# Layer one's routing: tiles 0-3 inside the first attention's second batch, tiles 4-7 in layer two's order

## The chip, the cores and the metric

The kernel runs on one core of one Trainium2 chip. The core has four engines with queues of their own: TensorE (PE in the rows: matrix products and 128x128 transposes, PEld its weight loads), VectorE (DVE), ScalarE (ACT) and GpSimd (POOL). A fifth queue, SyncE (SP), here only issues transfers. An engine works through its queue in order; an instruction that waits on a semaphore holds up everything queued behind it. The metric is device time in microseconds (us) for one execution.

## The reference

Four layers work on x, 1024 tokens of 256 numbers. Each adds to x what it computes from the layernormed x:

```python
x = x + attn_a(_layernorm(x), ...)   # plain attention, 2 batches of 512 tokens
x = x + ffn(_layernorm(x), ...)      # "layer one" of the feed-forward
x = x + attn_b(_layernorm(x), ...)   # 16 heads, window of 128 tokens
x = x + ffn(_layernorm(x), ...)      # "layer two", same weights

def _moe_block(x2d, wg_router, w_gate, w_up, w_down, ws_gate, ws_up, ws_down):
    scores = jax.nn.softmax(x2d @ wg_router.T, axis=-1)      # 32 experts
    topk_w, topk_idx = jax.lax.top_k(scores, TOP_K)          # 6 for each token
    topk_w = topk_w / (jnp.sum(topk_w, axis=-1, keepdims=True) + 1e-20)
    pos = jnp.cumsum(oh, axis=0) - 1                         # place of a token in its expert
    ...
    valid = pos_in_e < C                                     # at most C = 384 tokens per expert
    ...                                                      # experts: silu(x wg) * (x wu) wd
    sh = jax.nn.silu(x2d @ ws_gate) * (x2d @ ws_up) @ ws_down
    return y + sh
```

A token's place in an expert is its number among all tokens that chose it, so the places of tokens 512 to 1023 need the choices of tokens 0 to 511.

## The kernel before

The 1024 tokens lie in eight tiles of 128 (`x_tok`, one token per partition). A feed-forward layer has three parts. **Routing** of a group of tiles: VectorE normalises the tiles into `xn`; TensorE turns them (transposes into PSUM); ScalarE rounds them into `xT_hi` and VectorE subtracts to get the rest, `xT_lo` (products of fp32 numbers are made of three products of such halves, `matmul3`, L331-L337); TensorE makes the logits; VectorE finds six experts for each token (`choosing`, L1427-L1477, with one exponential on ScalarE in it); TensorE counts, with small bf16 products, how many earlier tokens chose each expert (`count_earlier`); VectorE turns counts into slot numbers (`placing`, L1479-L1501). For each tile and each of its six choices GpSimd then issues one **scatter**, an indirect DMA that writes 128 rows of `xn` into `token_rows` in DRAM (L1942). All 48 scatters of the layer must land (`sent`) before SyncE loads the rows of the first expert. **The shared expert**: three blocks of 128 hidden units by two halves of tokens, u = 0 to 5; for each u, gate and up products on TensorE, silu on ScalarE, `gated_by_up` on VectorE, rounding on ScalarE, `rest_of_hidden` on VectorE, down products on TensorE. **The experts**: 32 of them, one after the other, bound by TensorE.

The counter `s["routed"]` of a layer goes up by four for each group: logits read (LOGITS, 1), choices known (PICKS, 2), gates written (GATES, 3), slot numbers written (PLACES, 4).

The first attention runs its two batches of four tiles as a loop of two rounds on TensorE, ScalarE and VectorE (`attention_a_pe`, `_act`, `_dve`). TensorE's order in a round: turn, Q and K products, values, four scores, four transposes of probabilities, context, output. VectorE's: `xT_lo`, copies of the values, then maxima and probabilities in turn, then the layernorm of the next four tiles (in the second round that is already layer one's norm of tiles 0-3), then the output added to x.

Layer one's routing stands behind the attention, in two halves of four tiles (`route_pe`, and the `layer == 0` branches of `ffn_act` and `ffn_dve`). Logits come transposed: 6 products of 128x512, a copy to SBUF, 4 transposes back. VectorE's order: `xT_lo` of tiles 0-3, the start of the norm of tiles 4-7, choosing for 0-3, a weight split, placing for 0-3, the rest of the norm, then all of it for tiles 4-7, then the list of over-full experts, then the shared expert. Layer two already does its routing in three groups, the first two of them amid the second attention, and there the logits come token by token (`logits_by_token`: the tokens are the stationary side, 6 products of 32 columns per tile). Its last two tiles are routed between the pieces of the shared expert: up-projection 0, turning, logits, then the hidden tiles 0 and 1 between the choosing and the placing.

SyncE loads the second attention's weights (4 MB, `w_qkv_b`) once x is finished (`a["x"]` at 4, L510), into a part of SBUF that also holds the raw router weights. GpSimd clears a buffer (`zeroed`) between the two halves of the scatters.

## Time and profile before

| what | us |
|---|---|
| three timed runs | 930.48, 934.45, 936.87; median 934.45 |
| the profiled execution | 937.53 |
| its span, first to last instruction | 935.5 |
| busy: TensorE / VectorE / ScalarE / GpSimd | 774.7 / 568.9 / 471.8 / 404.4 |

Mean granted TensorE clock in the profile: 0.907. The profiled execution is one run of its own, and 2.0 us of it lie around the span. In the rows below a line number (L...) is one of the kernel before; times count from the start of the span; a timeline row names the start, the duration, the engine, the line, the operation with its output and inputs, and how long the engine was idle before it and what ended that. Consecutive equal rows are merged (x8: eight of them).

### The profile page before, as it was taken

The numbers are of one execution on the slowest core, as the hardware profiler recorded it, in microseconds if no ns is written. First come the engines' busy times: TensorE is split into PE (matmuls) and PEld (weight loads), VectorE is DVE, ScalarE is ACT, GpSimd is POOL, SyncE is SP. The second block draws the span as 40 slices with busy tenths as digits, with TensorE's granted clock in tenths as the row PEclk, the third lists the DMA queues.
The fourth block names the chain that finished last, engine by engine and source line by source line (L and its number), as shares of the span: only waits on it lengthen the run. The fifth ranks groups of instructions, "written<-read, shape, count | busy, mean of one in ns | idle before, by whom it ended". The sixth has DMA issues, their size and how long they took to land.

```text
span 935.5 us, 15069 instructions
## 1 busy us (share of the span) xinstructions
PE 774.7 (83%) x4460; PEld 657.6 (70%) x4460; DVE 568.9 (61%) x1952; ACT 471.8 (50%) x1359; POOL 404.4 (43%) x323
## 2 busy tenths in 40 slices
PE   3887475599999717679899998989888989999954
PEld 3464264599999615558788877778776789999943
DVE  4524664366666165588795977976776666665512
ACT  2222132366666223566575666665564356666621
POOL 2100377478777503232230313312274727767750
PEclk9898678699999756899999999999999999999965
DMA  9940634699998520000000000000043479999854
GB/s 356 426 166 22 256 138 163 212 241 240 251 241 211 101 94 0 1 2 1 1 1 1 1 1 1 1 1 1 14 152 112 151 223 254 238 245 236 185 106 151
DMA packets 74304, 121.64 MB, mean 130 GB/s; under 512 B 14467, under 2 KB 51059, under 8 KB 72307
## 3 DMA queue, kind: packets, MB, share of 16 engines
q1 hardware_dynamic: 48240, 90.07, 28.2%
q0 software_dynamic: 23472, 27.18, 15.0%
q10 hardware_dynamic: 2515, 3.46, 1.2%
q8 instruction: 36, 0.59, 0.2%
q14 instruction: 41, 0.34, 0.1%
HBM read 73.72 MB, written 51.51 MB: 134 GB/s over the span
## 4 chain that ended last, share of the span: by engine, by line
PE 55%; DVE 18%; issue 9%; ACT 5%; DMA 5%; POOL 4%; ACTq 1%; SPq 1%; DVEq 0%; POOLq 0%
PE bank L335 8%; PE bank L337 8%; PE bank L336 8%; PE bank L779 6%; PE bank L781 6%; POOL token_rows L1942 4%; PE bank L918 3%; PE bank L743 3%; PE bank L953 3%; DVE over L1793 2%; PE bank L584 2%; DVE over L1761 2%; PE bank L942 2%; DMA over<-in_w_down 2%; DVE over L1755 2%
## 5 line engine op out<-in xcount | busy, mean ns | idle before, releaser
L335 PE MATMUL bank<-halves 128*112 128x256 f32 (+4 forms) x438 | 143.4, 327 | 8.2 <-DVE halves L1675 5.5
L1942 POOL DMA_INDIRECT token_rows<-xn,slot_ids x96 | 95.8, 998 | 109.7 <-issue 97.0
L336 PE MATMUL bank<-halves 128*112 128x256 f32 (+4 forms) x438 | 130.5, 298 | 0.0
L337 PE MATMUL bank<-halves 128*112 128x256 f32 (+4 forms) x438 | 130.3, 297 | 0.0
L335 PEld LDWEIGHTS bank<-halves 128*112 128x112 f32 (+1 forms) x438 | 84.6, 193 | 13.6 <-DVE halves L1670 6.7
L1257 ACT ACTIVATE over<-bank 128x128 f32<-128x128 f32 x192 | 50.6, 278 | 78.6 <-PE bank L337 78.6
L1634 DVE TENSOR_TENSOR x_tok<-x_tok,bank 112x256 f32<-112x256 f32 x64 | 26.9, 420 | 101.5 <-ACT x_tok L1133 94.9
L336 PEld LDWEIGHTS bank<-halves 128*112 128x112 f32 (+1 forms) x438 | 84.6, 193 | 3.5
L337 PEld LDWEIGHTS bank<-halves 128*112 128x112 f32 (+1 forms) x438 | 84.7, 193 | 1.1
L2025 POOL TENSOR_TENSOR over<-over 128x512 f32<-128x512 f32 x16 | 20.6, 1285 | 148.4 <-DVE over L1761 148.4
L2025 POOL TENSOR_TENSOR xn<-over 128x512 f32<-128x512 f32 x32 | 41.4, 1292 | 87.8 <-DVE over L1761 81.7
L1143 ACT ACTIVATE over<-bank,over 128x256 f32<-128x256 f32 x128 | 53.8, 472 | 48.9 <-PE bank L781 48.9
L1280 ACT ACTIVATE over<-over,nb,rqs 128x256 f32<-128x256 f32 (+1 forms) x128 | 72.6, 578 | 10.8 <-DVE nb L1781 10.8
L1775 DVE CUSTOM_DVE_ANT_0 over<-bank,mask 128x256 f32<-128x256 f32 (+1 forms) x128 | 45.5, 384 | 37.2 <-issue 37.2
L335 PE MATMUL bank<-halves,xT_hi 128*128 128x512 f32 (+1 forms) x128 | 56.9, 445 | 10.4 <-DVE over L1761 4.5
L953 PE MATMUL bank<-w_out_b_sb,over 128*128 128x256 f32 x256 | 64.9, 380 | 0.0
L918 PE MATMUL bank<-over 128*128 128x128 f32 x448 | 62.7, 285 | 2.1 <-DVE nb L1781 1.4
L1958 POOL DMA_INDIRECT slot_rows<-over,row_ids x32 | 54.3, 1696 | 22.1 <-ACT over L1143 13.0
L918 PEld LDWEIGHTS bank<-over 128*128 128x128 f32 x448 | 59.1, 198 | 6.0 <-DVE nb L1781 3.0
L1133 ACT ACTIVATE x_tok<-bank 128x512 f32<-128x512 f32 x64 | 38.3, 599 | 46.0 <-PE bank L337 39.2
L1958 POOL DMA_INDIRECT sums_even<-over,row_ids x32 | 51.1, 1595 | 23.4 <-issue 16.0
L1958 POOL DMA_INDIRECT expert_out<-over,row_ids x32 | 52.7, 1646 | 17.2 <-ACT over L1143 7.1
(266 smaller groups left out, 2058.6 us busy)
## 6 DMA issues: line engine op xcount, KB each, us to landing
over<-token_rows SPq DMA_DIRECT2D x64, 296.0 KB, 4.2
raw<-in_w_gate_up SPq DMA_DIRECT2D x44, 352.0 KB, 5.0
token_rows<-over SPq DMA_DIRECT2D x12, 1184.0 KB, 18.9
over<-in_w_gate_up SPq DMA_DIRECT2D x20, 352.0 KB, 5.2
over<-in_w_qkv_b SPq DMA_DIRECT2D x1, 4096.0 KB, 12.2
raw<-in_w_down SPq DMA_DIRECT2D x44, 88.0 KB
raw<-in_w_down SPq DMA_DIRECT2D x44, 64.0 KB
raw<-in_w_shared SPq DMA_DIRECT2D x6, 384.0 KB, 5.5
```

What stands on the lines that cost most here:

```text
L335: nc.tensor.matmul(out, hi, rhs_lo, start=start, stop=False)
L336: nc.tensor.matmul(out, lo, rhs_hi, start=False, stop=False)
L337: return nc.tensor.matmul(out, hi, rhs_hi, start=False, stop=stop)
L779: nc.tensor.matmul(bank[6 + par][:, of], h_sb[0:F_MAIN, par, x], w[0:F_MAIN, 0:D], start=True, stop=False)
L781: last = nc.tensor.matmul(bank[6 + par][:, of], h_sb[0:F_MAIN, par, x], w[0:F_MAIN, D:2 * D], start=False, stop=True)
L918: last = nc.tensor.matmul(bank[5 + n % 2][:, (2 * h + k) * P:(2 * h + k + 1) * P], qT[:, t % 2, 2 * g + h, :], kT[:, (t - 1 + k) % 3, g, : ...
L953: last = nc.tensor.matmul(bank[4][:, 0:D], encT[:, h, :], w_out_b_sb[:, h, :], start=h == 0, stop=h == NQ - 1)
L1143: nc.scalar.activation(rows_out[:, e % OUTS, m, :], bank[6 + par][:, m * D:(m + 1) * D], ACT.Copy, scale=gates[:, e, m:m + 1]).then_inc(s[ ...
L1280: last = nc.scalar.activation(p_b[:, n % 2, h, keys], s_b[:, n % 2, h, keys], ACT.Exp, bias=nb[:, n % 4, h:h + 1], scale=rqs[:, t % 2, 2 * ...
L1942: nc.gpsimd.indirect_dma_start(out=token_rows, out_offset=bass.IndirectOffsetOnAxis(ap=slot_ids[:, i, k:k + 1], axis=0), in_=xn[:, xn_tile ...
L1958: nc.gpsimd.indirect_dma_start(out=sums[par], out_offset=bass.IndirectOffsetOnAxis(ap=row_ids[:, e, m:m + 1], axis=0), in_=rows_out[:, e % ...
L2025: nc.gpsimd.tensor_tensor(roped[PLACE[c]], by_twos(rope_a[:, c % 2]), by_twos(rope_b[:, c % 2]), ALU.add).then_inc(bb["rot"], 1)
```

## The change

The two-round loops become written-out rounds, so that the second can differ. `xT_hi` and `xT_lo` of the second batch now lie in the upper half of their tiles, since the lower half takes tiles 0-3 for layer one. In the second round:

- VectorE normalises tiles 0-3 behind `xT_lo`, subtracts for them, and then does their choosing and placing between the maxima and probabilities and behind them; it splits shared weight 0 ahead of the last additions to x.
- TensorE puts the turning, the logits (token by token) and the counting of tiles 0-3 between its products; the values come in two pieces, between and behind the scores.
- ScalarE rounds tiles 0-3 behind the Q and K copies and does the exponential behind the second softmax exponential. Shared weights 0 and 1 are rounded at the end of the attention.

Behind the attention, tiles 4-7 go through layer two's code: up-projection 0, turning, logits token by token, hidden tiles 0 and 1 between choosing and placing; then hidden tile 2, the list of over-full experts and the rest. The routing tiles of the first group have a place of their own (`first_route`), where SyncE's weight load will go, so that load waits for their slot numbers as well. GpSimd's clearing between the halves waits for x rather than for `routed`.

```diff
+        first_route, _ = part(DC * P, 6, BT, E)
...
             sp.wait_ge(a["x"], 2 * BATCHES)
+            sp.wait_ge(f[0]["routed"], PLACES)
             sp.dma_start(w_raw_b, w_qkv_b.rearrange("p c n -> p (c n)")).then_inc(wb_loaded, 16)
...
         def attention_a_pe(pe):
-            with pe.Fori(0, BATCHES) as b:
+            for b in range(BATCHES):
...
+                if b == 0:
+                    values(0)
+                    values(1)
+                    pe.wait_ge(a["qk"], 2 * DC * b + 2 * DC)
+                    for q in range(BT):
+                        scores(q)
+                else:
+                    pe.wait_ge(a["x"], 2)
+                    pe.wait_ge(a["xn"], BT * (BATCHES + 1))
+                    turn_four(pe, s, 0, 6)
+                    pe.wait_ge(a["qk"], 2 * DC * b + 2 * DC)
+                    scores(0)
+                    scores(1)
+                    pe.wait_ge(const_loaded, 64)
+                    pe.wait_ge(a["wlo"], 2)
+                    pe.wait_ge(s["xhi"], DC)
+                    pe.wait_ge(s["xlo"], DC)
+                    logits_by_token(pe, s, 0)
+                    values(1)
+                    scores(2)
+                    scores(3)
+                    pe.wait_ge(s["routed"], LOGITS)
+                    values(0)
                 for q in range(BT):
                     probs_transposed(q)
                 pe.wait_ge(a["pt"], BT * b + BT)
                 pe.wait_ge(a["v"], 2 * b + 2)
+                if b:
+                    count_earlier(pe, s, 0)
...
                 pe.wait_ge(a["ctx"], DC * b + DC)
+                if b:
+                    pe.wait_ge(s["counted"], 1)
...
         def ffn_pe(pe, layer):
...
             if layer == 0:
-                up(0, 0)
-                count_earlier(pe, s, 1)
+                pe.wait_ge(a["x"], 2 * BATCHES)
             else:
                 pe.wait_ge(bb["x"], TILES)
-                up(0, 0)
-                pe.wait_ge(s["xn"], 4)
+            up(0, 0)
+            pe.wait_ge(s["xn"], 4)
+            if layer == 0:
+                turn_four(pe, s, 1, 2)
+            else:
                 turn_pair(pe, s, 2)
-                pe.wait_ge(s["xhi"], DC + 2)
-                pe.wait_ge(s["xlo"], DC + 2)
-                logits_by_token(pe, s, 2)
+            pe.wait_ge(s["xhi"], DC + 2)
+            pe.wait_ge(s["xlo"], DC + 2)
+            logits_by_token(pe, s, s.last)
             for u in range(1, 2 * SHT):
                 up(u // 2, u % 2)
-                if layer and u == 2:
-                    pe.wait_ge(s["routed"], LOGITS + 2 * PLACES)
+                if u == 2:
+                    pe.wait_ge(s["routed"], LOGITS + PLACES * s.last)
                 down((u - 1) // 2, (u - 1) % 2)
-                if layer and u == 1:
-                    count_earlier(pe, s, 2)
+                if u == 1:
+                    count_earlier(pe, s, s.last)
...
         def attention_a_act(act):
+                if b:
+                    round_four(act, s, 0, 6)
...
                 for q in range(1, BT):
                     exponentials(q)
+                    if b and q == 1:
+                        route_exponentials(act, s, 0)
                     copy_probs(q - 1)
...
+            shared_weights_act(act, s, 0)
+            shared_weights_act(act, s, 1)
...
         def attention_a_dve(dve):
-                maximum(0)
-                for q in range(1, BT):
-                    maximum(q)
-                    probabilities(q - 1)
-                probabilities(BT - 1)
-
-                normalise(steps, BT - BT * b, a["xn"])
+                if b == 0:
...
+                else:
+                    dve.wait_ge(a["x"], 2)
+                    normalise(steps, 0, a["xn"])
+                    rest_of_four(dve, s, 0, 6)
+                    choice, places = choosing(dve, s, steps, 0), placing(dve, s, steps, 0)
+                    maximum(0)
+                    maximum(1)
+                    some(choice, 2)
+                    probabilities(0)
+                    keep_values(0, 1)
+                    maximum(2)
+                    probabilities(1)
+                    keep_values(1, 0)
+                    maximum(3)
+                    some(choice, 7)
+                    probabilities(2)
+                    some(choice, 9)
+                    probabilities(3)
+                    finish(choice)
+                    finish(places)
+                    shared_weights_dve(s, 0)
...
         def ffn_dve(dve, layer, between=None):
+            first, n = s.groups[s.last]
             if layer == 0:
-                split_tokens(0)
                 dve.wait_ge(a["x"], 2 * BATCHES)
-                second = normalising(steps, BT, s["xn"], place=0)
-                for _ in range(2 * BT + 4):
-                    next(second)
-                finish(choosing(dve, s, steps, 0))
-                shared_weights_dve(s, 0)
-                finish(placing(dve, s, steps, 0))
-                finish(second)
-                split_tokens(1)
-                finish(choosing(dve, s, steps, 1))
-                finish(placing(dve, s, steps, 1))
...
+            normalise(steps, first, s["xn"], place=xn_tile(first), n=n)
+            if layer == 0:
+                shared_weights_dve(s, 1)
+            gated_by_up(0)
+            if layer == 0:
+                rest_of_four(dve, s, 1, 2)
+            else:
                 rest_of_pair(dve, s, 2)
...
+            choice = choosing(dve, s, steps, s.last)
+            some(choice, 2)
+            rest_of_hidden(0)
+            finish(choice)
+            gated_by_up(1)
+            rest_of_hidden(1)
+            finish(placing(dve, s, steps, s.last))
+            gated_by_up(2)
+            rest_of_hidden(2)
...
                     else:
-                        pool.wait_ge(s["routed"], 1)
+                        pool.wait_ge(a["x"], 2 * BATCHES)
```

`some(ops, n)` runs the next n instructions of such a list and `finish(ops)` the rest. `turn_four` is four tiles' transposes (8), `round_four` ScalarE's two roundings, `rest_of_four` VectorE's two subtractions.

## Rows read from the trace of the kernel before

**Rows 1.** Busy time in a stretch: length, each engine's busy us (instructions), PEclk, DMA share, GB/s

```profile
162.00:170.00 8.00, 0.00 (x0) 0.00 (x0) 0.00 (x0) 0.00 (x0) 6.46 (x8) 0.50 0.29 114
```

**Rows 2.** The chain that ended last, at the first expert: start us, us, what

```profile
167.71 2.48 DMA token_rows<-xn,slot_ids
...
174.41 1.12 PE bank L743 x4
```

**Rows 3.** GpSimd's timeline (start us, us, line, operation, idle before): the scatters, 48 such rows

```profile
106.09 1.15 POOL L1942 DMA_INDIRECT token_rows<-xn,slot_ids  x1 [60.68 <-issue]
...
137.59 0.97 POOL L1942 DMA_INDIRECT token_rows<-xn,slot_ids  x1 [0.16 <-issue]
...
167.71 0.97 POOL L1942 DMA_INDIRECT token_rows<-xn,slot_ids  x1 [0.30 <-issue]
```

**Rows 4.** VectorE's timeline: last addition to x, and both halves' slot numbers

```profile
91.12 0.69 DVE L1405 TENSOR_TENSOR x_tok<-x_tok,bank 128x512 f32 x1 [0.97 <-PE bank L590]
...
104.87 0.18 DVE L1500 SCALAR_TENSOR_TENSOR slot_ids<-top,over 128x24 uint32<-128x24 f32 x1
...
124.02 0.18 DVE L1500 SCALAR_TENSOR_TENSOR slot_ids<-top,over 128x24 uint32<-128x24 f32 x1
```

**Rows 5.** TensorE's timeline: scores, context, four tiles turned, next product, counting

```profile
64.33 7.03 PE L563 MATMUL bank<-over 128*128 128x512 f32 x16
...
76.51 9.95 PE L584 MATMUL bank<-over 128*128 128x512 f32 x16 [0.69 <-ACT over L1037]
...
90.80 1.04 PE L641 MATMUL bank<-identity,xn 128*128 128x128 f32 x8
93.50 0.47 PE L335 MATMUL bank<-xT_lo,wr_hi 128*128 128x512 f32 x1 [1.66 <-DVE xT_lo L1516]
...
101.05 0.45 PE L603 MATMUL bank<-picked,before 128*128 128x32 bf16 x10 [4.57 <-DVE picked L1463]
```

**Rows 6.** VectorE's timeline, first attention's second batch

```profile
54.46 1.29 DVE L1373 TENSOR_TENSOR xT_lo<-bank,xT_hi 128x512 fp32r<-128x512 f32 x2 [0.27 <-ACT xT_hi L1022]
...
71.39 0.69 DVE L1382 TENSOR_REDUCE mx<-bank 128x1 f32<-128x512 f32 x1 [0.24 <-PE bank L563]
...
74.48 0.49 DVE L1391 TENSOR_SCALAR over<-over,rl 128x512 f32<-128x512 f32 x1
...
79.11 1.38 DVE L313 TENSOR_SCALAR xn<-x_tok,mean_var,row_rstd 128x256 f32 x4
```

**Rows 7.** TensorE's timeline, layer two: first of 12 logits products, product after them

```profile
722.01 0.25 PE L335 MATMUL bank<-wr_lo,xT_hi 128*128 128x32 f32 x1 [1.50 <-DVE xT_lo L1425]
...
723.34 0.48 PE L335 MATMUL bank<-xT_lo,halves 128*128 128x512 f32 x1
```

**Rows 8.** VectorE's timeline, choosing for tiles 0-3: first rest step, last steps, split behind

```profile
97.51 0.29 DVE L1440 TENSOR_REDUCE small<-over 128x4 f32<-128x128 f32 x1 [0.37 <-ACT over L1059]
...
100.70 0.29 DVE L1463 TENSOR_TENSOR picked<-over 128x128 bf16<-128x128 f32 x1
...
102.31 0.95 DVE L1417 TENSOR_TENSOR halves<-raw,halves 128x768 fp32r<-128x768 f32 x1
```

**Rows 9.** VectorE's timeline: placing begins; a hidden tile's second instruction

```profile
122.10 0.28 DVE L1486 SCALAR_TENSOR_TENSOR over<-bank,over 128x128 f32<-128x128 f32 x1
...
129.16 0.69 DVE L1533 TENSOR_TENSOR halves<-over,halves 128x512 fp32r<-128x512 f32 x1 [0.70 <-ACT halves L1101]
```

**Rows 10.** VectorE's timeline, layer two: last addition to x; last slot numbers

```profile
714.86 0.41 DVE L1744 TENSOR_TENSOR x_tok<-x_tok,bank 128x256 f32<-128x256 f32 x1
...
731.67 0.17 DVE L1500 SCALAR_TENSOR_TENSOR slot_ids<-top,over 128x12 uint32<-128x12 f32 x1
```

**Rows 11.** SyncE's queue, layer two: the store of x for the sums

```profile
752.59 0.38 SPq L452 DMA_DIRECT2D sums_even<-x_tok  x1
```

**Rows 12.** Busy time in two more stretches, columns as in rows 1

```profile
91.80:168.70 76.90, 40.89 (x197) 31.57 (x196) 40.28 (x147) 17.32 (x30) 48.41 (x50) 0.75 0.50 184
120.00:128.00 8.00, 3.15 (x43) 2.09 (x42) 7.38 (x37) 0.00 (x0) 6.00 (x7) 0.91 0.32 116
```

More of the change, by code:

```diff
@@ L574, in probs_transposed @@
                     last.then_inc(a["pt_mm"], 1)
-                for q in range(BT):
-                    scores(q)
+                if b == 0:
[21 more added lines that the diff above has]
+                    values(0)
                 for q in range(BT):
@@ L594, in attention_a_pe, with turn_four @@
                         last.then_inc(a["o_mm"], 1)
+        def turn_four(pe, s, k, first_bank):
+            first, n = s.groups[k]
+            for c in range(DC):
+                for i in range(n):
+                    last = nc.tensor.transpose(bank[first_bank + c][:, i * P:(i + 1) * P],
+                                               xn[:, xn_tile(first + i), c * P:(c + 1) * P], identity[:, :])
+                last.then_inc(s["xnT"], 1)
         def count_earlier(pe, s, k):
@@ L673, in up @@
                 if u == 1 and layer == 0:
[L674 removed]
+                    pe.wait_ge(s["counted"], 1)
                 if u >= 2:
@@ L1095, in ffn_act @@
                 nc.scalar.activation(gated[:, h, :], bank[4 + 3 * h][:, :], ACT.Silu).then_inc(s["silu"], 1)
-                if layer and u == 0:
+                if u == 0 and layer:
                     round_pair(act, s, 2)
+                elif u == 0:
+                    round_four(act, s, 1, 2)
                 act.wait_ge(s["hid"], s.earlier["hid"] + u + 1)
@@ L1101, in ffn_act @@
                 nc.scalar.activation(h_hi[:, h, :], hid[:, h, :], ACT.Copy).then_inc(s["hhi"], 1)
-                if layer and u == 0:
-                    exponentials(2)
+                if u == 0:
+                    route_exponentials(act, s, s.last)
                 if h == 0 and 1 <= j < SHT - 1:
@@ L1361, in attention_a_dve @@
             dve.wait_ge(x_loaded, 32)
-            normalise(Steps(dve, a["step"]), 0, a["xn"])
+            steps = Steps(dve, a["step"])
+            normalise(steps, 0, a["xn"])
             dve.wait_ge(a["whi"], 1)
@@ L1405, in attention_a_dve, with some, finish, rest_of_four @@
                     nc.vector.tensor_tensor(xt, xt, split(bank[6 + k][:, :], 2), ALU.add).then_inc(a["x"], 1)
-                assert steps.n == STEPS_A, steps.n
+        def some(ops, n):
+            for _ in range(n):
+                next(ops, None)
+        def finish(ops):
+            for _ in ops:
+                pass
+        def rest_of_four(dve, s, k, first_bank):
+            first, n = s.groups[k]
+            tok = slice(first * P, (first + n) * P)
+            for c in range(DC):
+                dve.wait_ge(s["xhi"], DC * k + c + 1)
+                nc.vector.tensor_tensor(xT_lo[:, c, tok], bank[first_bank + c][:, :], xT_hi[:, c, tok].bitcast(F32),
+                                        ALU.subtract).then_inc(s["xlo"], 1)
         def add_sums(dve, layer, b):
@@ L1594, in ffn_dve @@
             nc.vector.memset(turn[:, :], 0.0).then_inc(s["routed"], 1)
-            if layer == 0:
-                shared_weights_dve(s, 1)
-            for u in range(3 * layer, 2 * SHT):
+            for u in range(3, 2 * SHT):
                 gated_by_up(u)
@@ L1721, in split_weights_b @@
                                         ALU.subtract).then_inc(bb["wlo"], 1)
-        def some(ops, n):
-            for _ in range(n):
-                next(ops, None)
         def attention_b_dve(dve):
```

132 lines of the change are left out of this document (42 added, 90 removed).

## The prediction

> **What bounds the kernel now.** I read the busy time of each engine over short stretches first, then the chain that ended last, then each engine's timeline around the first feed-forward layer. Just before the experts start, from 162 to 170 us, TensorE, VectorE and ScalarE do nothing and GpSimd issues eight scatters [rows 1]. The chain says what they wait for: the last scatter's data move from 167.71 for 2.48 us, and behind the load of the rows that it completes, the expert transposes on the path run at 174.41 [rows 2]. So what sets the start of the experts is the end of 48 scatters, one per token tile and choice. They run without a gap from 106.09 to 168.7; the second 24 take 137.59 to 168.7 = 31.1 us, one per 1.30 us, against 0.97 us that a row shows as busy [rows 3]. Their inputs come from VectorE: the slot numbers of tiles 0-3 are there at 105.05 and those of tiles 4-7 at 124.20, both after x itself is finished, at 91.12 + 0.69 = 91.81 [rows 4]. The second slot numbers are 14 us early, since GpSimd is still at the first half. From the start of the first scatter to the experts nothing but GpSimd's queue counts: 62.6 us.
>
> The change takes the first half's routing out of this stretch. The question is therefore when each half's slot numbers come now, and whether GpSimd is free by then.
>
> **The second batch of the first attention.** Before, its TensorE order ends with 2.9 us of values (up to 64.33) and 7.03 us of scores (16 records, to 71.2), and the context products start at 76.51 [rows 5]. Added in it:
> - Normalising tiles 0-3 moves from behind the probabilities, where it runs from 74.9 to 79.11 + 1.38 = 80.5, so 5.6 us [rows 6], to behind xT_lo, which ends at 55.75 [rows 6]. It ends at 61.4, just when the Q and K products end (64.33 less 2.9). These products hide it; without them it would cost 5.6.
> - TensorE turns four tiles (8 transposes, 1.04 us by the same eight at 90.80 [rows 5]) and does 24 small logits products. The nearest rows are the 12 of layer two, 722.01 to 723.34, so 0.111 us each at full clock and 2.7 us for 24 [rows 7]. Both are on the engine's path, and the last products of the batch end 3.7 later, at 75.0 with a short wait for Q and K.
> - VectorE now copies the last values, with those products behind it, before the last maximum. That maximum starts at 76.0 where it started at 71.39 [rows 6], and ends at 76.8 with its negation. Then come 7 choosing steps, one probability (0.16 + 0.49), 9 choosing steps and another probability; the 16 steps take 97.51 to 100.99 = 3.5 us [rows 8], so it is 81.6. Before, that one ended at 74.48 + 0.49 = 74.97 [rows 6]. So 6.6 us of delay go through VectorE, and 3.7 of them would be there on TensorE alone.
> - Ten counting products before the context, 0.45 [rows 5], make 7.0; with the rounding above I take 6.9. The bounds are 3.8 (all of choosing finds idle time) and 11.3 (all of 97.51 to 105.05, choosing, a split of shared weights and placing, is exposed on top of the 3.8). The value is nearer the lower one, as the order in the code puts 3.5 us of choosing ahead of the last two probabilities and the rest behind them, beside TensorE's 10 us of context.
>
> Context and output products are left as they were. TensorE is idle before the context already, and the new idle (76 to 83) is only longer, so I cost no further clock loss there. x is then ready at 91.81 + 6.9 = 98.7. The first half's slot numbers come at 83.5 (context start) + 2.1 for placing (122.10 to 124.20 [rows 4, 9]) = 85.6, against 105.05. The 24 scatters can start at 86.6 (1.04 between number and scatter, from 105.05 to 106.09 [rows 3, 4]) and end at 117.7. The splits of shared weight 0 stand before the last addition to x on VectorE; they wait for ScalarE, which does them behind its last context copy while TensorE makes the output products, so I cost them at nothing; uncovered they are 0.95 [rows 8].
>
> **The last four tiles, after x.** In order on the chain: normalising 5.6 [rows 6]; turning, rounding and subtracting 2.7, from 90.80 to the next product at 93.50 [rows 5]; 24 logits products 2.7 at full clock; two choosing steps of 0.29, as the last but one in rows 8 are, 0.6; the rest of the first hidden tile 0.69, which now stands between them; the rest of choosing 4.8 (97.51 to 102.31, when a split starts behind it [rows 8]); the second hidden tile's two instructions 2.1 (0.69 each and 0.70 between them for ScalarE [rows 9]); placing 2.1; handoffs 0.4, an estimate. That is 21.7. By the window rows, TensorE's granted clock is at its lower level, 0.50 or 1.2 GHz, in a stretch where it does nothing [rows 1]; here it will have done some 1 us of work between the first up-projection and the logits, so I double the logits: 24.4 us after x, at 98.7 + 24.4 = 123.1. From below, layer two does the same order with two tiles in 715.27 to 731.84 = 16.6 us [rows 10]; from above, today's order takes 91.81 to 124.20 = 32.4. I take 24.4 because each of its terms is a row of this stage. Other moved pieces cost nothing: the first up-projection and the split of shared weight 1 lie beside normalising and turning; the extra switches of ScalarE's function table lie in its waits, as in layer two's same order; SyncE's big weight load waits for x anyway, since the new wait ahead of it (slot numbers, 85.6) is over by then, and queued behind it are only a shared weight and the experts' weights, which nothing needs before the second slot numbers. GpSimd's wait for x (98.7) before its small memset stands behind the first 24 scatters (117.7) and is met.
>
> **Sum.** Second half: 123.1 + 1.0 + 31.1 = 155.2. GpSimd is free at 117.7, so its queue does not bind; there are 5 us of idle in it. The old end was 168.7: 13.5 us earlier. Is something else late then? The shared expert must be done as well. In layer two the store of x that waits for it is issued at 752.59, 20.8 after the slot numbers [rows 10, 11]; here 123.1 + 20.8 = 144, 11 us before the scatters end. So from the scatters on, everything moves as a block: the profiled execution, 937.53 (span 935.5), would be 924.0. The median of the runs shown is 934.45, 3.1 below it, and the gain is the same in either: 934.45 - 13.5 = **921.0 us**.
>
> **Rivals.**
> 1. *One unbroken queue.* If the second slot numbers come before 117.7 (19 us after x, near layer two's 16.6), the 48 scatters run through from 86.6: 86.6 + 62.6 = 149.2, a gain of 19.5, 915.0 us. For it: full clock, and handoffs hidden as in layer two. Against: twice the tiles. Chance 0.08.
> 2. *The routing chain stays long.* The attention pays its upper bound (11.3 rather than 6.9), or the time from x to slot numbers stays near today's 32.4. The latter alone gives 98.7 + 32.4 + 32.1 = 163.2, a gain of 5.5, 929.0 us; both give 167.6 and a gain of 1.1, hardly to be measured. For it: every step on VectorE waits for one on TensorE or ScalarE, and the in-order queues now hold hidden tiles between the routing steps. Against: layer two's 16.6. Chance 0.18.
> 3. *Slower: scatters and VectorE keep each other out.* The first 24 scatters now lie beside VectorE's densest work. From 91.8 to 168.7 that engine is busy 40.28 us [rows 12], nearly all of which would now fall beside scatters. If a scatter could not be issued while VectorE works, they would end at 86.6 + 62.6 + 40.3 = 189.5, 20.8 later than now: 955.3 us. It decides from 19.5 us of mutual blocking, about half of that work. Against: between 120 and 128 VectorE is busy 7.38 of 8.00 us and GpSimd still issues one per 1.3 us [rows 12], and the mean over all 48 is 62.6 / 48 = 1.30, the same as over the second 24 (31.1 / 24), a third of which run with VectorE idle [rows 1, 3]. I give it 0.03. The Trainium skill, "SBUF — State Buffer", section "Who interferes with whom", speaks for this rival: VectorE's two-port modes and GpSimd hold a common pair of ports one at a time, and the loser stands still. By that rule the time would be the one just given, if all of VectorE's work held the pair; the trace shows no such stop beside the instructions of this stage.
> 4. Something not seen here (0.03), spread on both sides.
>
> The forecast has 0.68, for a gain from 9 to 18 us. Its own range is 916 to 925. With rival 1 below it and the single long chain of rival 2 above, the range is 914.5 to 929.5. A measurement of this kernel can tell about 1% (9.3 us) from no change. Faster by more than that: 0.68 + 0.08 + a little of rival 2 = 0.79. Within it: the rest of rival 2 and half of the unseen, 0.16. Slower: 0.05.
>
> **What would show it.** Right: the first scatter near 86.6 and the 24th before 118; a gap of about 5 us in GpSimd's queue; x complete near 98.7; second slot numbers near 123; the last scatter near 154; experts 13 to 14 us earlier, and an unchanged length from there. Wrong: context products starting well after 84 (VectorE's steps exposed in the attention), more than 25 us from x to the second slot numbers, scatters at a pitch over 1.4 us, or the store of x waiting for the shared expert after the scatters have landed.

## The result, and the profile after

The changed kernel takes **919.31 us** (median of 4 runs, 916.82 to 920.21) against 933.05 us before (4 runs on the same chip): ratio 0.9845, 95% interval 0.9803 to 0.9888. In a later comparison of 5 runs against 11 it took 918.92 against 932.56, ratio 0.9855 [0.9828, 0.9883]. The gain is 13.7 and 13.6 us.

The profiled execution took 920.21 us, its span is 918.2. The chain that ended last, at the first expert (start us, us, what), answers to [rows 2]:

```profile
152.31 2.47 DMA token_rows<-xn,slot_ids
154.80 2.82 DMA over<-token_rows
157.66 1.13 PE bank L751 x4
```

The same three links set the start of the experts, 16.75 us earlier (157.66 against 174.41). The load of the rows took 3.76 before by the same chain and takes 2.82 now. That 0.9 is no effect of the change: in the runs below, whose code there is the same, this load takes from 2.73 (e11) to 3.83 (e2).

GpSimd's timeline, answering to [rows 3] (start us, us, line, operation, idle before): the first scatter of each half, the last of each, and one in between.

```profile
86.26 1.15 POOL L1967 DMA_INDIRECT token_rows<-xn,slot_ids  x1 [40.87 <-issue]
...
116.27 1.01 POOL L1967 DMA_INDIRECT token_rows<-xn,slot_ids  x1 [0.30 <-issue]
117.25 0.35 POOL L1963 MEMSET over<- 128x256 f32 x1
122.73 0.97 POOL L1967 DMA_INDIRECT token_rows<-xn,slot_ids  x1 [5.13 <-DVE slot_ids L1549]
...
141.92 1.14 POOL L1967 DMA_INDIRECT token_rows<-xn,slot_ids  x1 [0.30 <-issue]
...
152.31 0.97 POOL L1967 DMA_INDIRECT token_rows<-xn,slot_ids  x1 [0.30 <-issue]
```

The reader is to look at the bracket of 122.73. Before, the 48 scatters were one unbroken row; now the queue is idle for 5.13 us in the middle, and what ends the idle time is VectorE's second slot numbers. So GpSimd's queue no longer binds all the way from its first scatter: the chain now goes through attention, x, and the routing of tiles 4-7, and then through 24 scatters. The last scatter ends at 153.28, where it ended at 168.68: 15.4 us earlier.

VectorE's timeline, answering to [rows 4, 6]:

```profile
75.69 0.68 DVE L1392 TENSOR_REDUCE mx<-bank 128x1 f32<-128x512 f32 x1
...
80.51 0.49 DVE L1401 TENSOR_SCALAR over<-over,rl 128x512 f32<-128x512 f32 x1
...
85.04 0.18 DVE L1549 SCALAR_TENSOR_TENSOR slot_ids<-top,over 128x24 uint32<-128x24 f32 x1
...
97.61 0.69 DVE L1438 TENSOR_TENSOR x_tok<-x_tok,bank 128x512 f32<-128x512 f32 x1 [0.97 <-PE bank L619]
...
112.14 0.29 DVE L1484 TENSOR_REDUCE small<-bank 128x4 f32<-128x128 f32 x1 [5.45 <-PE bank L337]
...
121.75 0.18 DVE L1549 SCALAR_TENSOR_TENSOR slot_ids<-top,over 128x24 uint32<-128x24 f32 x1
```

The last maximum starts 4.3 us later than in [rows 6], and the last probability ends at 81.00 (before: 74.97 by the prediction's working). The first slot numbers stand ahead of x now. From x (97.61 + 0.69 = 98.30) to the second slot numbers (121.93) it is 23.6 us, of which 5.45 is a wait for the logits.

TensorE's timeline, answering to [rows 5]:

```profile
61.42 1.04 PE L630 MATMUL bank<-identity,xn 128*128 128x128 f32 x8
...
78.43 1.02 PE L576 MATMUL bank<-identity,over 128*128 128x128 f32 x4 [2.52 <-DVE over L1401]
81.05 1.12 PE L576 MATMUL bank<-identity,over 128*128 128x128 f32 x4 [1.60 <-DVE over L1401]
82.86 0.45 PE L641 MATMUL bank<-picked,before 128*128 128x32 bf16 x10 [0.69 <-ACT over L1049]
83.14 9.93 PE L611 MATMUL bank<-over 128*128 128x512 f32 x16
...
104.07 1.09 PE L630 MATMUL bank<-identity,xn 128*128 128x128 f32 x8 [2.70 <-DVE xn L313]
106.83 0.36 PE L335 MATMUL bank<-wr_lo,xT_hi 128*128 128x32 f32 x1 [1.67 <-DVE xT_lo L1454]
107.03 0.37 PE L336 MATMUL bank<-wr_hi,xT_lo 128*128 128x32 f32 x1
```

The last two transposes of probabilities wait 2.52 and 1.60 us for VectorE. The context starts at 83.14 and takes 9.93, as long as the 9.95 before. The logits of tiles 4-7 follow one another at 107.03 - 106.83 = 0.20 to 0.21 us, twice the 0.111 of [rows 7], for 24 products.

Busy time by stretch, columns as in [rows 1]: the last scatters, then the stretches around the context.

```profile
146.00:153.00 7.00, 0.00 (x0) 0.00 (x0) 0.00 (x0) 0.00 (x0) 5.48 (x6) 0.50 0.34 130
62.00:76.00 14.00, 13.91 (x77) 9.71 (x75) 7.13 (x17) 3.64 (x9) 0.00 (x0) 1.00 0.01 1
76.00:95.00 19.00, 13.50 (x39) 6.70 (x40) 8.13 (x43) 5.71 (x12) 6.91 (x7) 0.73 0.12 48
```

The first row is the picture of [rows 1] at an earlier time: three engines stand still for the scatters. The third is for later: the granted clock is 0.73 where the context runs.

The pair of profiles differs by 17.3 us of span and the medians by 13.7. The profiled execution of before lies 4.5 us above its median (937.53 against 933.05) and above every timed run of that kernel, the one of after 0.9 above its own median. A single profile also drifts ahead of the change, in code that is the same in all: the turn with which the second batch begins came at 53.19 before, at 53.16 after, and from 47.60 to 53.23 in the runs below. Behind the last scatter the same code took from 759.4 us (e2) to 766.8 (before, the longest of the 14 profiles). They are therefore compared by lengths between events of one execution.

### The profile page after: what moved, and what is told of

It reads as the page before. It is cut to its first block, busy times and chain, and to the rows that moved or that the text cites. A ratio compares the mean times of both kernels' runs of the same rounds, so it can differ in the third digit from the quotient of the medians.

```text
span 918.2 us, 15020 instructions
## 1 busy us (share of the span) xinstructions
PE 767.9 (84%) x4488; PEld 654.5 (71%) x4488; DVE 567.8 (62%) x1952; ACT 473.0 (52%) x1359; POOL 401.7 (44%) x323
## 4 chain that ended last, share of the span: by engine, by line
PE 57%; DVE 21%; issue 9%; ACT 5%; DMA 5%; POOL 2%; ACTq 1%; DVEq 0%; POOLq 0%; SPq 0%
PE bank L335 9%; PE bank L337 8%; PE bank L336 8%; PE bank L787 6%; PE bank L789 6%; PE bank L926 3%; PE bank L751 3%; PE bank L961 3%; DVE over L1818 2%; PE bank L611 2%; POOL token_rows L1967 2%; PE bank L950 2%; DVE over L1786 2%; DVE over L1780 2%; DMA over<-in_w_down 2%
## 5 line engine op out<-in xcount | busy, mean ns | idle before, releaser
L335 PE MATMUL bank<-halves 128*112 128x256 f32 (+4 forms) x438 | 141.3, 323 | 8.8 <-DVE halves L1704 5.5
L337 PE MATMUL bank<-halves 128*112 128x256 f32 (+4 forms) x438 | 128.7, 294 | 0.0
L336 PE MATMUL bank<-halves 128*112 128x256 f32 (+4 forms) x438 | 128.6, 294 | 0.0
L335 PEld LDWEIGHTS bank<-halves 128*112 128x112 f32 (+1 forms) x438 | 82.8, 189 | 14.2 <-DVE halves L1699 6.6
L336 PEld LDWEIGHTS bank<-halves 128*112 128x112 f32 (+1 forms) x438 | 82.9, 189 | 3.2
L337 PEld LDWEIGHTS bank<-halves 128*112 128x112 f32 (+1 forms) x438 | 83.0, 190 | 1.0
L335 PE MATMUL bank<-halves,xT_hi 128*128 128x512 f32 (+1 forms) x128 | 56.2, 439 | 11.6 <-DVE over L1786 4.3
L1983 POOL DMA_INDIRECT slot_rows<-over,row_ids x32 | 52.4, 1637 | 29.0 <-ACT over L1150 13.3
L950 PE MATMUL bank<-over 128*128 128x256 f32 x224 | 59.4, 381 | 0.8 <-ACT over L1299 0.7
```

What stands on the lines that cost most here:

```text
L335: nc.tensor.matmul(out, hi, rhs_lo, start=start, stop=False)
L336: nc.tensor.matmul(out, lo, rhs_hi, start=False, stop=False)
L337: return nc.tensor.matmul(out, hi, rhs_hi, start=False, stop=stop)
L950: last = nc.tensor.matmul(bank[7][:, 0:D], v_b[:, (t - 1 + k) % 3, g * HD:(g + 1) * HD], pT_b[:, n % 2, k, :], start=k == keys_of(t)[0], s ...
L1983: nc.gpsimd.indirect_dma_start(out=sums[par], out_offset=bass.IndirectOffsetOnAxis(ap=row_ids[:, e, m:m + 1], axis=0), in_=rows_out[:, e % ...
```

## The experiments

All are edits of the changed kernel. None changes what is put out: the spare products and copies of some of them feed nothing. The lengths that they are judged by, in us, all read from the timelines: **A** from the turn that begins the second batch (L328 in both kernels) to the first context product; **B** the context products; **C** from x to the second slot numbers; **D** from these to the 25th scatter; **E** from its start to the end of the 48th. "(one)" marks a single run.

| run | A | B | C | D | E | time, ratio to before [95%] |
|---|---|---|---|---|---|---|
| before | 23.32 | 9.95 | 32.39 | 13.39 | 31.09 | |
| after | 29.98 | 9.93 | 23.63 | 0.80 | 30.55 | 919.31, 0.9845 [0.9803, 0.9888] |
| e1 | 29.97 | 9.28 | 23.81 | 9.46 | 30.66 | 926.87 (one) |
| e2 | 31.53 | 9.20 | 23.65 | 1.04 | 31.41 | 916.69 (one) |
| e3 | 29.98 | 9.37 | 23.61 | 5.08 | 30.41 | 919.13 (one) |
| e4 | 29.99 | 9.82 | 23.63 | 0.80 | 32.12 | 923.18 (one) |
| e5 | 31.51 | 9.30 | 21.38 | 0.80 | 31.14 | 916.67, 0.9821 [0.9773, 0.9870] |
| e6 | 27.12 | 7.11 | 24.33 | 0.81 | 30.71 | 913.59, 0.9798 [0.9749, 0.9847] |
| e7 | 31.54 | 9.25 | 21.54 | 0.80 | 31.89 | 916.95, 0.9832 [0.9794, 0.9871] |
| e8 | 27.16 | 7.11 | 19.24 | 4.49 | 30.75 | 912.20, 0.9774 [0.9727, 0.9820] |
| e9 (after again) | 29.99 | 9.78 | 23.60 | 0.80 | 30.43 | 918.92, 0.9855 [0.9828, 0.9883] |
| e10 | 29.49 | 7.11 | 24.01 | 0.80 | 31.53 | 915.63, 0.9826 [0.9796, 0.9856] |
| e11 | 27.17 | 7.11 | 22.31 | 0.99 | 30.61 | 909.56, 0.9760 [0.9729, 0.9791] |
| e12 (e8 again) | 27.11 | 7.11 | 19.27 | 4.51 | 30.86 | 912.40, 0.9780 [0.9753, 0.9807] |

### Does the early start of the scatters pay? (e1)

```diff
                 pool.wait_ge(s["routed"], PLACES * (g + 1))
+                if layer == 0 and g == 0:
+                    pool.wait_ge(a["x"], 2 * BATCHES)
```

> GpSimd holds the first 24 scatters until x is finished (98.3 in the changed kernel), all else as changed. Theory: the end of the 48 scatters sets the start of the experts. The first scatter then starts near 99.3 and the 48 run unbroken for 62.6 us, to 161.9 instead of 153.3: 8.6 us slower than the changed kernel, span near 926.8. Rival: only the second slot numbers (121.9) count, and the early first half is worth nothing: no change, span 918.

GpSimd's timeline of this run, first, 25th and 48th scatter:

```profile
97.53 1.15 POOL L1969 DMA_INDIRECT token_rows<-xn,slot_ids  x1 [51.73 <-issue]
...
129.74 0.97 POOL L1969 DMA_INDIRECT token_rows<-xn,slot_ids  x1 [0.17 <-issue]
...
159.43 0.97 POOL L1969 DMA_INDIRECT token_rows<-xn,slot_ids  x1 [0.30 <-issue]
```

The queue is unbroken again (0.17 before the 25th, where after had 5.13), 62.9 us from 97.53 to 160.40, and D grows from 0.80 to 9.46. From the second slot numbers to the end of the scatters it is 40.1 us against 31.35: 8.8 lost. So of the gain, that much comes from scattering tiles 0-3 ahead of x; the routing of tiles 4-7 alone would leave GpSimd's queue as the bound. From the turn to the end of the scatters e1 is still 7.1 us shorter than the kernel before (108.4 against 115.5): its first scatter follows x by 1.06 us, where it followed by 14.28.

### Is the idle time in the queue real slack, and the second half bound by its slot numbers? (e2, e3)

```diff
...
                 pool.wait_ge(s["routed"], PLACES * (g + 1))
+                if layer == 0 and g == 0:        # e2; g == 1 in e3
+                    for k in range(2):
+                        nc.gpsimd.memset(zeros, 0.0).then_inc(paused, 1)
+                        pool.wait_ge(paused, k + 1)
```

> Two memsets of 2.06 us on GpSimd behind the first slot numbers, ahead of the first scatter. Theory: the first half has 5.1 us of room before the second slot numbers, so 4.1 us disappear: last scatter still near 153.3, span 918. Rival: GpSimd's queue binds from its start, 4.1 us slower, span 922.

> The same two memsets behind the second slot numbers, ahead of the 25th scatter. Theory: they lie on the path whole: last scatter near 157.4, experts and span 4.1 us later, span 922.3. Rival: something else (the shared expert, a transfer) ends near the scatters and takes a part up: 0 to 2 us.

The same pause in two places. GpSimd's timeline of e2, around the pause and at the change of halves:

```profile
86.97 4.20 POOL L1968 MEMSET over<- 128x2368 f32 x2 [41.52 <-DVE slot_ids L1550]
92.14 1.15 POOL L1972 DMA_INDIRECT token_rows<-xn,slot_ids  x1 [0.97 <-POOL over L1968]
...
123.88 0.97 POOL L1972 DMA_INDIRECT token_rows<-xn,slot_ids  x1 [0.17 <-issue]
```

and of e3, at the change of halves:

```profile
117.84 4.22 POOL L1968 MEMSET over<- 128x2368 f32 x2 [2.99 <-DVE slot_ids L1550]
122.86 0.97 POOL L1972 DMA_INDIRECT token_rows<-xn,slot_ids  x1 [0.80 <-POOL over L1968]
```

Ahead of the first half the pause costs 1.04 - 0.80 = 0.24 us in D; ahead of the second it costs 5.08 - 0.80 = 4.28, all of it. The whole times of the two single runs (916.69 and 919.13) show it less well: e3 began its second batch 3.6 us earlier than e2 did (49.60 against 53.23), an example of the drift above.

### Do VectorE's copies keep the scatters out? (e4)

```diff
             split_gate_up(1)
+            if layer == 0:
...
+                for k in range(14):
...
+                    nc.vector.tensor_copy(free[k % 2], zeros[:, 0:ZERO // 2]).then_inc(paused, 1)
```

> 14 fp32 copies from SBUF to SBUF, 128x1184, on VectorE where it is idle beside the last scatters (from 143.4 on). Theory from the traces: scatters and VectorE do not hold each other up; pitch stays 1.28, span within 1 us of 918. Rival (the shared pair of ports): a scatter can't be issued while such a copy runs; the copies take 9 to 18 us, so the last scatter comes up to 9 us later, at up to 162, with the experts behind it.

VectorE's timeline (the fourteen copies, merged) and GpSimd's, beside them and ahead of them:

```profile
142.93 10.09 DVE L1686 COPY over<-over 128x1184 f32<-128x1184 f32 x14
```

```profile
138.92 0.97 POOL L1974 DMA_INDIRECT token_rows<-xn,slot_ids  x1 [0.30 <-issue]
140.20 0.97 POOL L1974 DMA_INDIRECT token_rows<-xn,slot_ids  x1 [0.30 <-issue]
...
142.96 1.58 POOL L1974 DMA_INDIRECT token_rows<-xn,slot_ids  x1 [0.30 <-issue]
144.85 1.14 POOL L1974 DMA_INDIRECT token_rows<-xn,slot_ids  x1 [0.30 <-issue]
146.29 1.13 POOL L1974 DMA_INDIRECT token_rows<-xn,slot_ids  x1 [0.30 <-issue]
```

They do, a little. The scatters go from one per 1.28 us to one per 1.44, and one copy takes 10.09 / 14 = 0.72: exactly two copies for each scatter. A scatter that comes up during a copy waits for that copy to end and then gets in; it doesn't wait for the train. E is 32.12 against 30.55, so 10.09 us of copies cost 1.6: neither nothing, as expected, nor the rival's 9. This one-instruction wait is in all the traces, and it explains the long scatters among them: the 141.92 of after (1.14) began during a weight split on VectorE, from SBUF into SBUF, whose instruction ran from 141.59 to 142.20. In all 14 traces a scatter that begins during such a split or copy takes as much longer than 0.97 us as is left of the VectorE instruction, less 0.12 (and no longer where less than that is left): with 0.36 left it took 1.21 (104.52 in after, split from 103.93 to 104.88), with 0.88 left 1.73 (122.41 in e1, split from 122.33 to 123.29). Beside additions to x, which read PSUM, none was longer than 0.98, with up to 0.58 left. The first scatter takes 1.15 in every run, in after with VectorE idle; apart from it, and with 0.97 as the undisturbed length, the three long ones of after lost 0.56 us, the four in the second half of e7 1.55, which is why its E is 31.89.

The Trainium skill, "SBUF — State Buffer", section "Who interferes with whom", says that VectorE in a two-port mode, or with two SBUF inputs against a GpSimd operation that reads SBUF, shares a pair of ports with GpSimd which one of them holds for a whole instruction. In kind the traces agree: it is such splits and copies that the long scatters meet. In size the bound is one VectorE instruction for each scatter.

### What is left in the routing of tiles 4-7? (e5, e7)

e5 puts eleven spare products of 512 columns behind the first up-projection and seven behind the turn (`warm(n)` issues n of them); e7 does choosing and placing ahead of the hidden tiles.

```diff
...
             up(0, 0)
+            if layer == 0:
+                warm(11)
             pe.wait_ge(s["xn"], 4)
             if layer == 0:
                 turn_four(pe, s, 1, 2)
+                warm(7)
```

> 18 spare products of 512 columns on TensorE, 11 behind up-projection 0 and 7 behind the turning of tiles 4-7, in time where it waits. Their result is not used. Theory: the 24 logits products then run at the full clock, 0.111 instead of 0.213 us each, so the second slot numbers come 2.4 us earlier (119.5), and so do the last scatter (150.9) and the end: span near 915.8. Rival: the products are slow for another reason, or VectorE takes the time up: no change.

C falls from 23.63 to 21.38. The granted clock from 95 to 125 us is 1.00 where after has 0.83, and the logits come at 0.11 us apart, as in layer two:

```profile
95.00:125.00 30.00, 27.77 (x165) 22.22 (x163) 22.29 (x87) 9.64 (x14) 22.34 (x23) 1.00 0.83 305
```

So the half clock of these 24 products is worth 2.3 us, and it comes from TensorE's waits ahead of them.

```diff
             some(choice, 2)
+            if layer == 0:
+                finish(choice)
+                finish(placing(dve, s, steps, s.last))
             rest_of_hidden(0)
             finish(choice)
             gated_by_up(1)
             rest_of_hidden(1)
-            finish(placing(dve, s, steps, s.last))
+            if layer:
+                finish(placing(dve, s, steps, s.last))
```

(With TensorE's counting ahead of the first down product.)

> For the last four tiles VectorE does all of choosing and placing before the rest of hidden tile 0 and hidden tile 1; TensorE counts ahead of the first down-projection. Theory: the interleaved hidden tiles stand on the path of the slot numbers: these come 2.7 us earlier (119.2), the shared expert has 11 us of room, the end comes 2.7 us earlier, span near 915.5. Rival: the shared expert, now later, or TensorE's order takes the place: no gain or a loss.

C is 21.54: the two hidden tiles between the routing steps cost 2.1 us. A is 1.55 longer than in after in both runs, and in e2; the granted clock from 62 to 76 us is 0.88 in these three and 1.00 in after, with the same code. The ratios lie 0.0024 (e5) and 0.0013 (e7) below that of after, 2.2 and 1.2 us, and the intervals overlap: by the whole times alone neither edit could be told from none, by C both can. From the turn to the end of the scatters e5 takes 99.4 us and e7 100.2, against 100.1 in after and 99.8 in e9: in these profiles the longer A and E take back most of what C gives.

### What is left in the attention? (e6, e10)

e6 spreads the choosing steps of tiles 0-3 over VectorE's idle gaps, in place of 7 and 9 of them ahead of the last two probabilities:

```diff
                     keep_values(0, 1)
+                    some(choice, 3)
                     maximum(2)
                     probabilities(1)
+                    some(choice, 8)
                     keep_values(1, 0)
                     maximum(3)
-                    some(choice, 7)
                     probabilities(2)
-                    some(choice, 9)
+                    some(choice, 2)
                     probabilities(3)
```

> In the attention's second batch VectorE's choosing steps move into its idle times: 3 before the third maximum, 8 behind the second probability, 2 before the last probability, the rest behind it. Theory: of the 6.5 us by which x comes later than in the kernel before, some 2.4 are these steps on VectorE; context starts at 80.8 instead of 83.3, x and both slot numbers 2.4 us earlier, span near 915.8. Rival: TensorE's added products are the bound there: at most 0.5 us earlier.

A is 27.12, 2.86 less, where 2.4 was expected. But B is 7.11 instead of 9.93 as well, which was not:

```profile
77.50 7.11 PE L611 MATMUL bank<-over 128*128 128x512 f32 x16
```

Two explanations were open: TensorE waits less ahead of the context and so keeps its clock, or the context is helped by something else in the new order. e10 keeps the order of after and only fills TensorE's two waits (2.52 and 1.60 us in after, ahead of the last two transposes of probabilities) with ten and eight spare products.

```diff
...
                 for q in range(BT):
                     probs_transposed(q)
+                    if b and q in (1, 2):
+                        warm(10 if q == 1 else 8)
```

> The changed kernel, unaltered, beside the others of this job: the same as its first runs, 919.3 us (916.8 to 920.2), ratio 0.985. All theories give this. Its trace shows how much of the profiled times is drift ahead of the change: in the eight runs so far the transposes of the second batch began anywhere from 49.8 to 53.2 us, with code ahead of them that is the same, so up to 3.3 us of a single profile's difference is no effect of an edit.

> Eighteen spare TensorE products (their result is unused) in the two waits ahead of the context products of the second batch, 2.5 and 2.0 us long, where VectorE chooses experts between two probabilities. Theory: those waits are what let the granted clock fall to 0.50 before the context products, which took 9.93 us instead of the 7.11 of the run with the choosing steps spread; with the waits filled the order is as in the changed kernel, the context still starts 21.7 us behind the turn of tiles 0-3, and takes 7.1: x, the second slot numbers and the experts 2.8 us earlier, 916.5 us. Rival: the spread order did it by itself (the earlier start, not the activity): context again 9.3 to 9.9 us, no gain, 919.3. A second rival: the spare products stand in the way, and the context starts 1 to 2 us later.

TensorE's timeline of e10, the spare products and what follows:

```profile
73.22 2.54 PE L605 MATMUL bank<-xT_hi,halves 128*128 128x512 f32 x10
75.98 0.66 PE L576 MATMUL bank<-identity,over 128*128 128x128 f32 x4 [0.22 <-DVE over L1407]
76.39 2.07 PE L605 MATMUL bank<-xT_hi,halves 128*128 128x512 f32 x8
78.60 0.66 PE L576 MATMUL bank<-identity,over 128*128 128x128 f32 x4
79.94 0.41 PE L647 MATMUL bank<-picked,before 128*128 128x32 bf16 x10 [0.69 <-ACT over L1055]
80.21 7.11 PE L617 MATMUL bank<-over 128*128 128x512 f32 x16
```

and its busy time in the stretch that in after had a granted clock of 0.73:

```profile
76.00:95.00 19.00, 16.62 (x68) 10.36 (x69) 10.02 (x45) 5.91 (x8) 8.98 (x9) 1.00 0.24 83
```

The clock is 1.00, B is 7.11, and nothing is delayed: A is 29.49 against 29.99 in e9, since the last two rows of transposes take 0.66 each where e9 has 1.11 and 1.12. The median is 3.3 us below that of after in the same comparison, with 2.8 expected; the intervals overlap by 0.0028. From the turn to the end of the scatters e10's profile gains 1.7 (98.2 against 99.8) and not the 3.2 of A and B, because C is 0.4 longer (granted clock 0.77 from 95 to 125 us, 0.83 in e9) and E 1.1 longer (three scatters met splits on VectorE). So the clock is what shortened the context in e6. It is also 0.5 of the 2.86 in A: at the same clock the two orders differ by 29.49 - 27.12 = 2.37, and that is what the order by itself is worth. All eight executions with the order of after and unfilled waits have B from 9.20 to 9.93, all four with the spread order 7.11. One thing stays open: in the spread order the two waits are 1.64 and 0.50 us long (e11, below), and so they were in the kernel before, which had 9.95. The length of these two waits alone therefore doesn't decide it.

### All of it together (e8, e12, e11)

e8 joins e5, e6 and e7; e12 is the same kernel beside the others of the last comparison; e11 joins e6 and e7 alone.

> The three before together. Their sum would be 7.5 us. Theory: the second slot numbers then come before GpSimd is through with the first half, and the queue of 48 scatters binds unbroken from the first slot numbers (2.4 us earlier): first scatter near 83.9, last one ending near 146.4, 6.9 us earlier, span near 911.3. Rival: the parts add up to 7.5 or more, or a stretch behind the scatters (shared expert, stores) cuts it to less than 5.

> All three edits again (the spare products, the spread choosing, the choosing and placing ahead of the hidden tiles), beside the changed kernel on one chip: 912 us (907 to 914 before), 7 us below the changed kernel in this job. It is bounded by GpSimd's queue: 48 scatters in 63.4 us from 1.04 us behind the first slot numbers. If its earlier time was drift, the gap to the changed kernel is 3 to 5 us.

> The choosing steps of tiles 0-3 spread over VectorE's idle gaps, and the last four tiles' choosing and placing ahead of the hidden tiles, without the spare products. Theory: in the run with all three edits the scatters ran unbroken, with the second slot numbers there 4.0 us before the 24th scatter ended; without the spare products they come 2.4 us later, still 1.6 before, so the time is the same as with all three, about 911 to 912 us. Rival: the second slot numbers come behind the 24th scatter, and the time is 1 to 2 us longer.

TensorE's timeline of e11, from the transposes of probabilities to the context:

```profile
74.44 1.04 PE L576 MATMUL bank<-identity,over 128*128 128x128 f32 x8
77.12 0.66 PE L576 MATMUL bank<-identity,over 128*128 128x128 f32 x4 [1.64 <-DVE over L1403]
78.27 0.66 PE L576 MATMUL bank<-identity,over 128*128 128x128 f32 x4 [0.50 <-DVE over L1403]
```

In e8 and e12 the second slot numbers come 4.5 us ahead of their first scatter, so the queue is unbroken again and C no longer counts. By the medians e8 is 7.1 us below the first runs of after and e12 6.5 below e9, with 6.9 and 7 expected. e11, at the change of halves, GpSimd and then VectorE:

```profile
114.05 0.97 POOL L1974 DMA_INDIRECT token_rows<-xn,slot_ids  x1 [0.30 <-issue]
115.02 0.34 POOL L1970 MEMSET over<- 128x256 f32 x1
115.52 0.97 POOL L1974 DMA_INDIRECT token_rows<-xn,slot_ids  x1 [0.17 <-issue]
```

```profile
114.35 0.18 DVE L1552 SCALAR_TENSOR_TENSOR slot_ids<-top,over 128x24 uint32<-128x24 f32 x1
```

The slot numbers (114.53) are there 0.5 us before the 24th scatter ends (115.02), not 1.6 as expected, but that is enough: idle 0.17. e11 takes 909.56 us, 9.4 below the changed kernel in the same comparison, and their intervals lie apart ([0.9729, 0.9791] against [0.9828, 0.9883]). From the turn to the end of the scatters its profile gains 6.4 of it (93.4 against 99.8); the rest is not traced to the edit. It is a version that beats both kernels. Against e12 its interval overlaps, so whether the spare products of e12 cost anything stays open.

## Why the prediction came out right

The forecast was 921.0 us, the measurement 919.31; the gain was put at 13.5 and measured at 13.7 (medians). Step by step, between the two profiles, whose second batches begin within 0.03 us of each other:

- **The bound.** Right: the end of the scatters starts the experts, before and after, and the block behind them moved with it. The rest of the span behind the last scatter is 766.8 us before and 764.9 after, a difference well within the 759.4 to 766.7 of the same code in the runs below.
- **The second batch.** Predicted +6.9 to the context, measured 83.14 - 76.51 = 6.63. The choice between the bounds of 3.8 and 11.3 was right for the reason given, the 3.5 us of choosing ahead of the last two probabilities. e6 moves most of these steps into idle time and has 6.63 - 2.86 = 3.77, the lower bound. The size was right, its make-up not quite: 0.5 of it is the lower clock of the last transposes (e10), for which the sum had no term. Normalising was hidden beside Q and K, as costed: TensorE's turn at 61.42.
- **Context at no further clock loss.** Right as a difference (9.93 against 9.95), and yet a step that missed something: the loss in the row of before, 2.8 us against 7.11 at full clock, was taken as given. In the changed kernel it belongs to TensorE's waits ahead of it, as e10 shows.
- **x and the first half.** x at 98.7, measured 98.30; first slot numbers 85.6, measured 85.22; first scatter 86.6, measured 86.26; GpSimd free at 117.7, measured 117.60, behind the memset.
- **From x to the second slot numbers.** Predicted 24.4, measured 23.63. The doubled logits were 5.4 against 106.83 to 111.94 = 5.1, and e5 shows that the doubling is the clock's. The hidden tiles between cost 2.1 by e7, against 0.69 + 2.1 = 2.8 in the sum.
- **The scatters.** 31.1 for 24 and 1.0 ahead of them; measured 30.55 and 0.80. The 31.1 held 0.70 us from scatters that met a VectorE split, the 30.55 only 0.17. Together with the 0.8 just named and 0.4 at x, the scatters end at 153.28 instead of 155.2.
- **The shared expert.** Its addition to x ends at 139.20 + 2.47 = 141.67 in VectorE's timeline, 11.6 us ahead of the last scatter's end; after one more weight split VectorE waits 16.03 us for the first expert's rows. It was put 11 us ahead.

Since these small errors are all on the same side, the profiles show more gain at the scatters than the 13.5 forecast: 15.4 between the two, 15.7 against e9. The medians show 13.7, with an interval from 10.5 to 18.4 us that holds all of these. That the forecast gain and the median agree within 0.2 us is luck in part; step by step the agreement is within 2 us. Why the medians show less than the profiles stays open, since of the kernel before only one execution has a trace, a long one.

VectorE's timeline of after, from the end of the shared expert to the first expert:

```profile
139.20 2.47 DVE L1637 TENSOR_TENSOR x_tok<-x_tok,bank 128x512 f32<-128x512 f32 x4
...
159.44 0.69 DVE L1644 TENSOR_TENSOR halves<-bank,halves 128x512 fp32r<-128x512 f32 x1 [16.03 <-ACT halves L1132]
```

Of the rivals, the unbroken queue missed by 4.3 us (second slot numbers at 121.93, GpSimd free at 117.60); e8, e11 and e12 make it true, by bringing the second slot numbers forward by more than the first. The long routing chain did not come. The mutual blocking of scatters and VectorE is the point where the argument was wrong though its chance was fair: "the trace shows no such stop beside the instructions of this stage" doesn't hold. A scatter of 1.29 us stood in GpSimd's timeline of before, at 129.41, beside the hidden tile's instruction that [rows 9] show at 129.16. The prediction read the mean pitch, in which a few long scatters of 48 drown. The mechanism is real, and its price in after is 0.56 us, not 40: what counts is how many scatters come up during such an instruction, not how long VectorE works. GpSimd's timeline of before, that scatter and the one ahead of it:

```profile
128.13 0.97 POOL L1942 DMA_INDIRECT token_rows<-xn,slot_ids  x1 [0.30 <-issue]
129.41 1.29 POOL L1942 DMA_INDIRECT token_rows<-xn,slot_ids  x1 [0.30 <-issue]
```

## What to carry to other kernels

When a queue binds, ask not only when its first input can come but when its second does: here moving half of the routing ahead paid only until the other half's inputs were late, and from there the next gain lay in the chain that makes them. Steps that are squeezed into another engine's critical loop belong in that engine's idle gaps, a few at a time; two blocks of 7 and 9 instructions at the end cost 2.4 us directly and, through the TensorE waits that they made longer, went with a lower clock that cost another 3.2 (A and B of e9 against e10). To judge one edit by single profiles, compare lengths between two events of one execution, since everything ahead may drift by more than the edit is worth.

## What the runs showed of the hardware

- A scatter on GpSimd that comes up while VectorE copies or splits from SBUF into SBUF waits for that one instruction: 0.97 us became as much as 1.73, by what was left of the VectorE instruction less 0.12, and beside back-to-back copies of 0.72 us the scatters fell into step with them, one per 1.44.
- TensorE's granted clock fell to its lower level (1.2 of 2.4 GHz) in a stretch with two waits of 2.52 and 1.60 us and four short transposes between them, and the context products that followed took 9.93 us; with spare products in these waits it stayed at 1.00, and they took 7.11. With waits of 1.64 and 0.50 it fell in the kernel before and stayed up in four of four executions with the choosing spread.
- The same code ahead of the change ran at a granted clock of 0.80 in some executions and 1.00 in others (30 to 47 us, after and e8), and the turn behind it began at 53.16 in the one and at 47.60 in the other.
